# Two routed stages rewritten: rows gathered by a token table, and a feed-forward that computes routed tiles in place of all experts

## The chip, the cores and the metric

The kernel runs on one core of a Trainium2 chip. The metric is device time in microseconds for one execution of the whole program; lower is better.

## The reference, cut to what matters

The program is a chain of eight residual layers on x of 4 x 256 tokens (1024 rows) with 256 columns, in float32: linear attention, mixture of experts (MoE), gated convolution scan, the same MoE again, softmax attention, an attention plus routed feed-forward block, delta attention, and that block again. The change touches the MoE and the feed-forward of the block.

```python
def _L0_ffn_ref(hidden_states, w_gate, w1, w3, w2):      # 8 experts, top 2, 256 -> 512 -> 256
    logits = SOFTCAP * jnp.tanh((x @ w_gate) / SOFTCAP)
    probs = jax.nn.softmax(logits, axis=-1)
    _, idx = jax.lax.top_k(probs, TOPK)
    weights = probs * jax.nn.one_hot(idx, E, dtype=probs.dtype).sum(-2)
    for e in range(E):
        h = jax.nn.silu(x @ w1[e]) * (x @ w3[e])
        out = out + h @ w2[e] * weights[:, e:e + 1]
...
# L1_ffn, after its attention: 8 experts of 176 hidden columns, top 2, and a shared one of 704
    h = _rms(x, w_ln2)
    top_w, top_i = jax.lax.top_k(jax.nn.softmax(h @ w_router), TOP_K)
    y = jnp.einsum('eti,eih->eth', jax.nn.silu(g) * u, w_down_e)
    routed = jnp.einsum('eth,te->th', y, combine)
    sh = jax.nn.silu(h @ w_sh_gate) * (h @ w_sh_up) @ w_sh_down
    x = x + (routed + sh * jax.nn.sigmoid(h @ w_sh_eg))
```

## The kernel before, in words

The 1024 rows lie in SBUF as 8 tiles of 128 rows (`X`). Each layer is a stage: every engine has its own queue of instructions, waits on semaphores order them across engines, and all engines meet at a barrier at the stage's end. A helper, `Norm`, normalises the rows, and TensorE turns them into `XT` (columns on partitions); it begins with 16 turns of the identity.

`moe` (line 461) runs twice. TensorE multiplies `XT` by the router (line 571), VectorE makes the softmax and the top-2 (line 444 on), TensorE counts by prefix sums (lines 577 to 580) which place each of the 2048 (token, choice) pairs has when pairs are sorted by expert and each expert's part is padded to whole tiles of 128: 23 tiles at most (`where`, line 712). GpSimd then scatters the normed rows, each with its row number and weight, into the DRAM array `slots` by 16 indirect DMAs (line 551), SyncE reads the 23 tiles back into `XS` in five groups (line 527), and TensorE loads the expert of every tile into 23 registers (line 583). Per tile TensorE turns the rows (line 592), multiplies with the gate weights (line 600) and the up weights (line 609), turns the hidden columns (line 619) and multiplies down (line 628), in fp32 and interleaved over neighbouring tiles. ScalarE takes the silu and scales the answer, and GpSimd adds it to the rows of `sums` in DRAM by an accumulating indirect DMA (line 561), each after the one before has landed.

`routed_ffn` (line 1381) runs twice. It treats the eight experts and the shared one as one dense layer of 17 tiles of 128 hidden columns over all 1024 tokens. Weights and activations are split into a high and a low part in fp32r (ScalarE casts the high part, lines 1602, 1618 and 1625; GpSimd subtracts for the low part, lines 1495, 1504 and 1506), and three products of parts replace one fp32 product. Per tile there are 24 up matmuls (line 1541) and 12 down matmuls (line 1556) of 512 columns. VectorE multiplies the hidden values by a token's weight for the expert, read from `CB`, into which SyncE spreads the weights by way of DRAM. The router (line 1520), softmax and top-2 stand ahead of the tiles on TensorE's path. At the end ScalarE copies the sums out of PSUM, TensorE turns them into rows (line 1575), VectorE adds them to `X` (line 1675), and GpSimd has added the input `XN` to `X` (line 1510).

## Time and profile before

| what | value |
|---|---|
| median of 3 runs | 2632.03 us (2627.54 to 2634.01) |
| the profiled execution's own time | 2635.1 us |
| its span, first to last instruction | 2633.0 us |
| mean granted TensorE clock | 0.857 |
| TensorE matmul busy | 2078.7 us, 79% |
| VectorE, ScalarE, GpSimd busy | 58%, 45%, 40% |
| `routed_ffn`, first and last instruction, first use | 814.2 to 989.1 us |
| the same, second use | 2453.7 to 2627.0 us |

The profile is one execution. PE is TensorE, DVE VectorE, ACT ScalarE, POOL GpSimd, SP SyncE. The granted clock is 1.00 at the upper of TensorE's two levels (2.4 GHz) and 0.50 at the lower (1.2 GHz). In timelines and chains the first number is the start in microseconds and the second the length; "x4" counts merged instructions, and the bracket names how long the engine was idle before and what released it. A matmul's shown length includes its way through the array, so successive ones overlap and the pace is read from the starts.

### The profile page before, as it was taken

How to read it: one execution, taken by the hardware profiler on the slowest of the kernel's cores; microseconds unless marked ns; L12 is line 12 of the kernel's file. 1: busy time of each engine (PE TensorE's matmuls, PEld its weight loads, DVE VectorE, ACT ScalarE, POOL GpSimd, SP SyncE). 2: the span in 40 equal slices, each digit the busy share in tenths (PEclk: the TensorE clock that was granted, in tenths of full speed). 3: DMA queues.
4: the chain of work that ended last, by engine and by line, in shares of the span. 5: the costliest groups of instructions: out<-in, count | busy, mean ns of one | idle time of the engine just before them, and what ended most of it. 6: DMA issues, size and time to landing. Idle time of an engine off the chain costs nothing. (4 is left out here: it accounts for less than half of the span.)

```text
span 2633.0 us, 45240 instructions
## 1 busy us (share of the span) xinstructions
PE 2078.7 (79%) x16876; PEld 1605.9 (61%) x16888; DVE 1525.1 (58%) x3266; ACT 1180.3 (45%) x2905; POOL 1044.7 (40%) x965
## 2 busy tenths in 40 slices
PE   8497438978887995967798577976789676779798
PEld 5365225646565874756587466865668665546686
DVE  2222642236675335787876876868778678357432
ACT  3211421126364333853566545655556555236433
POOL 0222012220002542586535864368623767100254
PEclk9698768989998997967799588996789777989799
DMA  8422013210003303321322213222122221120430
GB/s 288 132 24 48 9 39 71 25 44 2 23 2 97 142 0 70 106 73 33 113 80 78 69 50 100 89 63 81 57 89 81 67 69 65 37 55 2 126 113 16
DMA packets 138317, 179.47 MB, mean 68 GB/s; under 512 B 62048, under 2 KB 114544, under 8 KB 132992
## 3 DMA queue, kind: packets, MB, share of 16 engines
q1 hardware_dynamic: 129952, 166.46, 20.4%
q0 software_dynamic: 8160, 10.26, 2.5%
q8 instruction: 131, 2.15, 0.3%
q14 instruction: 74, 0.61, 0.1%
HBM read 154.52 MB, written 22.17 MB: 67 GB/s over the span
## 5 line engine op out<-in xcount | busy, mean ns | idle before, releaser
L2695 DVE SCALAR_TENSOR_TENSOR XT<-M_delta,CW_delta,XT 128x256 f32<-128x256 f32 x576 | 249.0, 495 | 67.7 <-ACT M_delta L2475 39.7
L2146 PE MATMUL PS<-XP_delta,X 128*128 128x268 f32 (+1 forms) x1024 | 247.2, 395 | 19.8 <-DMA X<-in_L_attn_b_heads 15.6
L2146 PEld LDWEIGHTS PS<-XP_delta,X 128*128 128x128 f32 x1024 | 196.0, 193 | 71.8 <-DMA X<-in_L_attn_b_heads 19.8
L1541 PE MATMUL PS<-XP_rffn,UW_rffn 128*128 128x512 f32 x816 | 195.3, 396 | 4.6 <-POOL UW_rffn L1495 4.6
L1541 PEld LDWEIGHTS PS<-XP_rffn,UW_rffn 128*128 128x128 f32 x816 | 156.4, 192 | 38.4 <-issue 5.4
L1273 ACT ACTIVATE PR_attn<-PS,NM_attn 128x256 f32<-128x256 f32 (+1 forms) x384 | 130.8, 448 | 103.5 <-DVE NM_attn L1343 103.5
L1495 POOL TENSOR_TENSOR UW_rffn<-W_rffn,UW_rffn 128x512 fp32r<-128x512 f32 x34 | 43.7, 1286 | 301.5 <-ACT UW_rffn L1602 301.5
L561 POOL DMA_INDIRECT sums<-XS_moe,token_moe x46 | 71.7, 1559 | 221.4 <-ACT XS_moe L661 207.0
L2613 ACT ACTIVATE S_delta<-S_delta,AO_delta 128x128 f32<-128x128 f32 x512 | 159.5, 393 | 0.0
L1663 DVE TENSOR_TENSOR SU_rffn<-PS,CB_rffn 128x512 f32<-128x512 f32 x68 | 47.0, 691 | 179.4 <-PE PS L1541 157.0
L2177 PE MATMUL PS<-KQ_delta,TR_delta 128*128 128x64 f32 x1024 | 133.8, 275 | 9.6 <-ACT TR_delta L2540 8.4
L1504 POOL TENSOR_TENSOR HP_rffn<-HF_rffn,HP_rffn 128x512 fp32r<-128x512 f32 x68 | 92.3, 1377 | 116.1 <-ACT HP_rffn L1625 116.1
L2177 PEld LDWEIGHTS PS<-KQ_delta,TR_delta 128*128 128x128 f32 x1024 | 126.4, 194 | 16.1 <-ACT TR_delta L2540 12.4
L1343 DVE TENSOR_REDUCE NM_attn<-PS 128x4 f32<-128x512 f32 (+1 forms) x144 | 94.9, 684 | 47.0 <-PE PS L1155 47.0
L2268 PE MATMUL PS<-GN_delta,TR_delta 32*128 32x64 f32 x1536 | 91.0, 407 | 37.2 <-ACT TR_delta L2619 37.2
L2268 PEld LDWEIGHTS PS<-GN_delta,TR_delta 32*128 32x128 f32 x1536 | 83.6, 308 | 53.5 <-issue 53.5
L1974 POOL TENSOR_SCALAR XT<-M_delta,CW_delta,CB_delta 128x256 f32<-128x256 f32 x64 | 53.0, 829 | 156.1 <-ACT M_delta L2475 156.1
L1613 ACT ACTIVATE SG_rffn<-PS 128x512 f32<-128x512 f32 x68 | 40.7, 598 | 156.6 <-PE PS L1541 156.6
L2473 ACT ACTIVATE XT<-PS,CB_delta,CW_delta 128x256 f32<-128x256 f32 x128 | 72.3, 565 | 84.2 <-PE PS L2146 82.4
L733 DVE COPY HT_moe<-PS 128x512 f32<-128x512 f32 x46 | 31.8, 692 | 134.7 <-PE PS L619 134.7
L2062 POOL TENSOR_TENSOR DD_delta<-DD_delta,A_delta 128x128 f32<-128x128 f32 (+2 forms) x96 | 90.9, 947 | 46.7 <-ACT A_delta L2567 39.5
L1556 PE MATMUL PS<-HP_rffn,DW_rffn 128*128 128x512 f32 x408 | 101.4, 399 | 3.9 <-POOL DW_rffn L1506 3.9
(459 smaller groups left out, 5259.5 us busy)
## 6 DMA issues: line engine op xcount, KB each, us to landing
M_delta<-gram_delta SPq DMA_DIRECT2D x32, 1280.0 KB, 6.0
X<-in_L_attn_b_heads SPq DMA_DIRECT2D x64, 512.0 KB, 3.5
EW<-in_L_ffn_w SPq DMA_DIRECT2D x24, 512.0 KB, 10.0
CB_rffn<-routes_rffn SPq DMA_DIRECT2D x20, 512.0 KB, 21.9
XN<-in_L_attn_b_outs SPq DMA_DIRECT2D x16, 512.0 KB, 3.7
F_delta<-in_L_attn_b_outs SPq DMA_DIRECT2D x4, 2048.0 KB, 9.5
W_rffn<-in_L_ffn_tiles SPq DMA_DIRECT2D x4, 1536.0 KB, 11.5
slots<-pad SPq DMA_DIRECT2D x2, 2967.0 KB, 14.1
```

The lines of the kernel that those rows point to most:

```text
L1273: last = nc.scalar.activation(PR[:, u % (2 * ROWS), j * w:(j + 1) * w], PS[:, r, j * w:(j + 1) * w], ACT.Exp, bias=NM[:, u % (2 * ROWS), j ...
L1343: nc.vector.tensor_reduce(NM[:, u % (2 * ROWS), 0:per], PS[:, r, :].rearrange("p (h j) -> p h j", h=per), AX.X, ALU.max, negate=True).then ...
L1504: nc.gpsimd.tensor_tensor(HP[1][:, r, x], HF[:, n, :], HP[0][:, r, x], ALU.subtract).then_inc(hl_d, 1)
L1541: last = nc.tensor.matmul(PS[:, 4 + 2 * n + q, :], UW[qw][:, r, (q * KD + k) * P:(q * KD + k + 1) * P], XP[qx][:, k, n * NB:(n + 1) * NB], ...
L1556: last = nc.tensor.matmul(PS[:, n * KD + q, :], DW[qw][:, r, q * P:(q + 1) * P], HP[qx][:, r, n * NB:(n + 1) * NB], start=start and step == 0,
L2062: last = nc.gpsimd.tensor_tensor(dd[:, :, :, tri(u - 1) + 1:tri(u)], dd[:, :, :, tri(u):tri(u + 1)], av[:, :, :, u:u + 1].broadcast_to([P, ...
L2146: last = nc.tensor.matmul(PS[:, 1 + i, 0:B * (WIN - halo)], WH[:, r, i, k, :], XP[:, k, :, n * BT + halo:n * BT + WIN], start=(k == 0), st ...
L2177: last = nc.tensor.matmul(PS[:, 5 * (g % 2), i * 2 * OC:(i + 1) * 2 * OC].rearrange("p (q t) -> p q t", q=2), TR[:, g % 3, i * P:(i + 1) * ...
L2268: last = nc.tensor.matmul(PS[:, 1 + k, at], NEW[rows, i], GN[rows, BLOCKS.index((s, jj + 1)), at], start=s == 0 and i == 0, stop=s == jj a ...
L2473: nc.scalar.activation(TMP[:, r, i], PS[:, 1 + i, 0:B * WIN].rearrange("p (b t) -> p b t", b=B)[:, :, TAPS - 1:], ACT.Identity, bias=CB[:, ...
L2613: done = nc.scalar.activation(S[:, lane, :], S[:, lane, :], ACT.Copy, scale=AO[:, lane:lane + 1])
L2695: nc.vector.scalar_tensor_tensor(TMP[:, r, i], RAW[:, r, i, :, tau:tau + BT], CW[:, i, h, tau:tau + 1], TMP[:, r, i], ALU.mult, ALU.add).t ...
```

## The change

In `moe` the rows are no longer scattered. SyncE writes the normed rows to DRAM once (`rows`). VectorE splits each pair's place into tile and lane (`at_least`, `tiles_up`, `lo`), builds a one-hot matrix of lanes per pair column (`spread`) and the values to be spread (`entry`: row number and, for `moe`, weight), and 16 fp32 matmuls sum them to a table: for each of 23 tiles and 128 lanes the token and its share. GpSimd then gathers each tile's rows by an indirect DMA, six tiles ahead. The experts of eight tiles are packed in one word, so three register loads and shifts replace 23 loads. TensorE turns the identity 20 times behind the ranks and 24 times ahead of the tiles. The filling of `slots` falls away.

In `routed_ffn` only the shared expert stays dense: 6 tiles of 128 hidden columns, split in fp32r as before, computed for the first 512 tokens before the routed part and for the other 512 after it. The routed part is 23 tiles of 128 gathered rows against one expert each, in fp32: two matmuls of 352 columns (gate and up), two turns of 88 hidden columns, two matmuls of 256 columns, and the turn of the gathered rows. Answers are written to DRAM, and 16 indirect DMAs gather them back by slot; VectorE adds them to `X` times their weight, adds the shared rows times their gate straight from PSUM, and adds `XN` to `X`. All weights of the shared part are split in the first half, up to three tiles ahead; GpSimd splits the first.

The new class `Routing`, which both stages use:

```diff
+class Routing:
...
+    def table(self, pe, spread):
+
+        nc, PS = self.core.nc, self.core.PS
+        w = (1 + self.weighted) * self.TILES
+        pe.wait_ge(self.entry_d, 1)
+        for j in range(2 * NT):
+            pe.wait_ge(self.spread_d, j // NT + 1)
+            last = nc.tensor.matmul(PS[:, 6, P:P + w], spread[:, j], self.entry[:, j].rearrange("p x t -> p (x t)"),
+                                    start=j == 0, stop=j == 2 * NT - 1)
+        last.then_inc(self.table_mm, 1)
+
+    def warm(self, bank, times):
+        nc = self.core.nc
+        for i in range(times):
+            nc.tensor.transpose(self.core.PS[:, bank, 0:P], self.core.ident[:], self.core.ident[:])
+
+    def experts(self, pe):
+
+        pe.wait_ge(self.owner_d, 1)
+        words = [pe.value_load(self.owner[0:1, w:w + 1], min_val=0, max_val=E ** 8 - 1) for w in range(3)]
+        return [pe.snap((words[t // 8] >> (3 * (t % 8))) & (E - 1)) for t in range(self.TILES)]
...
+        c.then(nc.vector.tensor_tensor(self.at_least, by_slot(self.where).broadcast_to([P, 2 * NT, t + 1]),
+                                       self.tile_at[:].unsqueeze(1).broadcast_to([P, 2 * NT, t + 1]), ALU.is_ge))
+        c.then(nc.vector.tensor_reduce(self.tiles_up[:], self.at_least, AX.X, ALU.add))
+        c.then(nc.vector.scalar_tensor_tensor(self.lo[:], self.tiles_up[:], -float(P), self.where[:], ALU.mult, ALU.add))
+
+    def spread(self, dve, spread, half):
+        nc = self.core.nc
+        h = slice(half * NT, (half + 1) * NT)
+        nc.vector.tensor_tensor(spread[:, h], self.lane[:].unsqueeze(1).broadcast_to([P, NT, P]),
+                                self.lo[:, h].unsqueeze(2).broadcast_to([P, NT, P]), ALU.is_equal).then_inc(self.spread_d, 1)
+
+    def entries(self, dve, c):
+        nc, t = self.core.nc, self.TILES
+        over = lambda x: x.unsqueeze(2).broadcast_to([P, 2 * NT, t])
+        nc.vector.scalar_tensor_tensor(self.value[:].rearrange("p (r i) -> p r i", r=2), self.lo[:].rearrange("p (r i) -> p r i", r=2),
+                                       -1.0, self.row[:].unsqueeze(1).broadcast_to([P, 2, NT]), ALU.mult, ALU.add)
+        c.then(nc.vector.tensor_tensor(self.in_tile, self.at_least[:, :, 0:t], self.at_least[:, :, 1:t + 1], ALU.subtract))
+        last = nc.vector.tensor_tensor(self.entry[:, :, 0], self.in_tile, over(self.value[:]), ALU.mult)
```

`moe`, on SyncE, GpSimd, TensorE and VectorE in turn:

```diff
+            norm.rows_ready(sp)
+            sp.dma_start(rows, XN[:]).then_inc(rows_out, 16)
             sp.wait_ge(g_in, 16)
-            sp.wait_ge(placed, 32 * NT * (layer_no + 1))
-            for i in range(len(GROUPS) - 1):
-                at = slice(GROUPS[i], GROUPS[i + 1])
-                sp.dma_start(XS[:, at], slots[:, at]).then_inc(x_in[i], 16)
...
+            routing.constants(pool)
+            pool.wait_ge(core.zeroed, 32)
+            pool.wait_ge(rows_out, 16)
+            pool.wait_ge(routing.token_d, 1)
+            for t in range(AHEAD):
+                gather(t)
...
+                if t + AHEAD < TILES:
+                    gather(t + AHEAD)
...
-            e = [pe.value_load(owner[0:1, t:t + 1], min_val=0, max_val=E - 1) for t in range(TILES)]
+            routing.ranks(pe)
+            routing.warm(4, 20)
+            routing.table(pe, spread)
+            e = routing.experts(pe)
+            routing.warm(4, 24)
...
-            nc.scalar.copy(XW[:, 0, :, 0:D], XN[:])
-            nc.scalar.copy(XW[:, 1, :, 0:D], XN[:]).then_inc(rows_d, 1)
...
+            routing.choose(dve, c, prob)
+            routing.place(dve, c)
+            routing.spread(dve, spread, 0)
+            routing.entries(dve, c)
+            routing.spread(dve, spread, 1)
+            routing.owners(dve, c)
+            routing.tokens(dve, c)
```

`routed_ffn`, SyncE and GpSimd:

```diff
+            norm.rows_ready(sp)
+            sp.dma_start(rows.rearrange("(i p) d -> p i d", p=P), G[:, 0]).then_inc(rows_out, 16)
+            sp.dma_start(EWR[:], a["L1_ffn_experts"]).then_inc(experts_in, 16)
+            for t in range(TILES):
+                sp.wait_ge(y_ev, t + 1)
+                sp.dma_start(answers[t * P:(t + 1) * P], XS[:, t]).then_inc(y_out, 16)
...
+            routing.constants(pool)
+            pool.wait_ge(first_in, 16)
+            nc.gpsimd.tensor_copy(UW[0][:, 0], W[:, 0, 0:UP]).then_inc(uh_d, 1)
+            up_low(0)
+            up_low(1)
+            down_low(0)
+            up_low(2)
+            for m in range(ST - 1):
+                hidden_low(m)
+                if m + 1 < ST:
+                    down_low(m + 1)
+                if m + 3 < ST:
+                    up_low(m + 3)
+            pool.wait_ge(rows_out, 16)
+            pool.wait_ge(routing.token_d, 1)
+            for t in range(3):
+                gather(t)
+            for t in range(3, TILES):
+                gather(t)
+            pool.wait_ge(routing.slot_d, 1)
+            pool.wait_ge(y_out, 16 * TILES)
+            for i in range(NT):
+                for r in range(2):
+                    nc.gpsimd.indirect_dma_start(
+                        G[:, r, i], None, answers,
+                        bass.IndirectOffsetOnAxis(ap=routing.slot[:, r, i:i + 1], axis=0)).then_inc(returned[i], 16)
```

`routed_ffn`, TensorE's order:

```diff
+            up(0, 0)
...
+            up(0, 1)
+            up(0, 2)
+            down(0, 0)
+            pe.wait_ge(log_d, 1)
+            routing.ranks(pe)
+            up(0, 3)
+            down(0, 1)
+            up(0, 4)
+            down(0, 2)
+            up(0, 5)
+            routing.table(pe, spread)
+            down(0, 3)
+            down(0, 4)
+            down(0, 5)
+            e = routing.experts(pe)
+            pe.wait_ge(h_d, ST)
+            pe.wait_ge(experts_in, 16)
+            pe.wait_ge(routing.token_d, 1)
+            for t in range(3):
+                turn(t)
+            pe.wait_ge(yt_ev, KD)
+            for t in range(TILES):
+                gate_up(t)
+                if t >= 1:
+                    turn_hidden(t - 1)
+                if t + 3 < TILES:
+                    turn(t + 3)
+                if t >= 2:
+                    answer(t - 2)
+            turn_hidden(TILES - 1)
+            answer(TILES - 2)
+            answer(TILES - 1)
+            up(1, 0)
+            pe.wait_ge(xk_d, TILES)
+            shared_rows(0, 6)
+            up(1, 1)
+            up(1, 2)
+            for m in range(ST):
+                down(1, m)
+                if m + 3 < ST:
+                    up(1, m + 3)
+            pe.wait_ge(h_d, 2 * ST)
+            shared_rows(1, 2)
```

`routed_ffn`, VectorE's order around the routed tiles:

```diff
+            routing.choose(dve, c, prob)
+            product(1)
+            product(2)
+            routing.place(dve, c)
+            routing.entries(dve, c)
+            product(3)
+            routing.spread(dve, spread, 0)
+            product(4)
+            routing.spread(dve, spread, 1)
+            nc.vector.tensor_copy(routing.slot[:].rearrange("p r i -> p (r i)"), routing.where[:]).then_inc(routing.slot_d, 1)
+            routing.owners(dve, c)
+            product(5)
+            low(5)
+            routing.tokens(dve, c)
...
+            c.then(nc.vector.tensor_tensor(X[:], X[:], XN[:], ALU.add))
+            j = 0
+            for x in range(ST, 2 * ST):
+                product(x)
+                low(x)
+                if x == ST:
+                    shared(0, 6)
+                for _ in range(2 * (0, 1, 1, 2, 1, 2)[x - ST]):
+                    routed(j)
+                    j += 1
+            routed(14)
+            routed(15)
+            shared(1, 2)
```

## Rows read from the trace of the kernel before

**Rows 1.** Page, busy time and share of the span of each engine, instructions
```profile
PE 2078.7 (79%) x16876; PEld 1605.9 (61%) x16888; DVE 1525.1 (58%) x3266; ACT 1180.3 (45%) x2905; POOL 1044.7 (40%) x965
```

**Rows 2.** Timeline, first use of `moe`: start us, us, engine, line
```profile
69.33 4.22 PE L571 MATMUL PS<-WG_moe,XT 128*128 128x8 f32 x32 [0.72 <-DVE XT L253]
...
81.74 0.29 DVE L712 TENSOR_REDUCE where_moe<-chosen_moe 128x16 f32<-128x128 f32 x1
...
82.55 1.24 POOL L551 DMA_INDIRECT slots<-XW_moe,slot_moe  x1 [19.48 <-DVE slot_moe L713]
...
101.78 0.96 POOL L551 DMA_INDIRECT slots<-XW_moe,slot_moe  x1 [0.30 <-issue]
...
106.63 0.66 PE L592 MATMUL PS<-ident,XS_moe 128*128 128x128 f32 x2 [26.93 <-DMA XS_moe<-slots]
...
108.35 3.62 PE L600 MATMUL PS<-EW,XK_moe 128*128 x4
```

**Rows 3.** Timeline of TensorE, second use of `moe`, tiles in steady state
```profile
434.78 1.88 PE L600 MATMUL PS<-EW,XK_moe 128*128 x4
...
438.65 0.38 PE L592 MATMUL PS<-ident,XS_moe 128*128 128x128 f32 x2
438.87 1.89 PE L628 MATMUL PS<-EW,HT_moe 128*128 x8
440.60 1.88 PE L600 MATMUL PS<-EW,XK_moe 128*128 x4
```

**Rows 4.** Windows: stretch, length, busy per engine, granted clock, DMA share, GB/s
```profile
72.00:74.00 2.00, 1.56 (x10) 1.46 (x9) 0.00 (x0) 1.98 (x2) 0.00 (x0) 0.59 0.00 0
106.60:113.20 6.60, 5.96 (x10) 2.80 (x11) 0.98 (x4) 0.60 (x1) 0.00 (x0) 0.50 1.05 350
412.00:539.00 127.00, 127.00 (x480) 78.55 (x479) 37.78 (x69) 23.09 (x43) 32.74 (x21) 1.00 0.20 23
852.00:878.00 26.00, 26.00 (x116) 21.50 (x115) 9.00 (x13) 10.54 (x20) 15.18 (x14) 1.00 1.02 344
2476.80:2482.00 5.20, 5.20 (x12) 4.09 (x13) 0.00 (x0) 0.32 (x1) 5.20 (x2) 0.50 0.48 117
2619.00:2620.00 1.00, 1.00 (x4) 0.71 (x4) 0.00 (x0) 0.00 (x0) 0.00 (x0) 0.50 0.00 0
```

**Rows 5.** Chain of waits, second use of `routed_ffn`: start us, us, engine, line
```profile
2462.97 5.05 PE PS L1520 x32
...
2493.34 5.44 PE PS L1541 x24
2498.78 2.72 PE PS L1556 x12
...
2617.69 4.59 PE PS L1556 x12
...
2626.33 0.66 DVE X L1675 x2
```

**Rows 6.** Timeline, start of `routed_ffn`: first use's router, second use's split
```profile
823.23 6.97 PE L1520 MATMUL PS<-WG_rffn,XT 128*128 128x9 f32 x32 [0.82 <-DVE XT L250]
...
2464.97 2.29 DVE L1643 TENSOR_TENSOR XP_rffn<-XT,XP_rffn 128x2048 fp32r<-128x2048 f32 x1 [2.02 <-ACT XP_rffn L1584]
```

**Rows 7.** Groups of instructions, `routed_ffn`: busy us, mean ns of one
```profile
L1504 POOL TENSOR_TENSOR HP_rffn<-HF_rffn,HP_rffn 128x512 fp32r<-128x512 f32 x68 | 92.3, 1377 | 116.1 <-ACT HP_rffn L1625 116.1
...
L1669 DVE TENSOR_TENSOR HF_rffn<-SG_rffn,SU_rffn 128x512 f32<-128x512 f32 x68 | 47.7, 702 | 6.5 <-DVE SU_rffn L1663 0.4
```

**Rows 8.** DMA issues: count, KB each, median us from issue to landing
```profile
sums<-XS_moe,token_moe POOLq DMA_INDIRECT x46, 3.8
...
XS_moe<-slots SPq DMA_DIRECT2D x2, 129.0 KB, 2.2
```

**Rows 9.** Timeline of the delta stage, GpSimd beside VectorE
```profile
1131.26 2.89 POOL L2099 TENSOR_TENSOR M_delta<-M_delta,DD_delta 128x1280 f32<-128x1280 f32 x1
...
1132.54 2.17 DVE L2726 TENSOR_TENSOR PS<-F_delta,DC_delta 128x512 f32<-128x512 f32 x1
```

More of the change, by code:

```diff
@@ L676, in _ @@
             c = Chain(dve, chain_v)
[L677 to L682 removed]
+            routing.tables(dve, c)
             dve.wait_ge(tanh_d, 1)
@@ L1439, in arrived @@
-    def arrived(engine, sems, count, m):
-        if m in GROUPS:
-            engine.wait_ge(sems[GROUPS.index(m)], count(GROUPS.index(m)))
-    def tiles(engine, body, ahead):
-        starts = [g - ahead for g in GROUPS[:-1]]
-        m = 0
-        while m < TILES:
-            end = min([g for g in starts if g > m] + [TILES - 1 if m < TILES - 1 else TILES])
-            if m % 2 == 1 and m not in starts and (end - m) // 2 >= 2:
-                with engine.Fori(0, (end - m) // 2) as j:
-                    body(2 * j + m, 1)
-                    body(2 * j + m + 1, 0)
-                m += (end - m) // 2 * 2
-            else:
-                body(m, m % 2)
-                m += 1
+    up_mm, silu_d, h_d, dn_mm, yt_ev, row_mm = (s.sem(n) for n in ("up_mm", "silu_d", "h_d", "dn_mm", "yt_ev", "row_mm"))
@@ L1459, in routed_ffn @@
+    token = routing.token
+    half = lambda n: slice(n * NB, (n + 1) * NB)
     with nc.Block() as block:
@@ new lines, in down @@
+            def down(n, m):
+                x = n * ST + m
+                if n == 0:
+                    pe.wait_ge(dh_d, m + 1)
+                    pe.wait_ge(dl_d, m + 1)
+                if x == ST:
+                    pe.wait_ge(y_ev, TILES)
+                pe.wait_ge(hh_d, x + 1)
+                pe.wait_ge(hl_d, x + 1)
+                for q in range(KD):
+                    for step, (qw, qx) in enumerate(PASSES):
+                        last = nc.tensor.matmul(PS[:, q, :], DW[qw][:, m, q * P:(q + 1) * P], HP[qx][:, x % 3],
+                                                start=m == 0 and step == 0, stop=m == ST - 1 and step == 2)
+                last.then_inc(dn_mm, 1)
@@ new lines, in gate_up @@
+            def gate_up(t):
+                pe.wait_ge(xk_d, t + 1)
+                if t >= 2:
+                    pe.wait_ge(hr_d, t - 1)
+                for k in range(KD):
+                    last = nc.tensor.matmul(PS[:, 2 + t % 2, 0:2 * I], XK[:, t % 4, k],
+                                            EWR[:, bass.ds(e[t], 1), k * 2 * I:(k + 1) * 2 * I].rearrange("p o n -> p (o n)"),
+                                            start=(k == 0), stop=(k == KD - 1))
+                last.then_inc(gu_mm, 1)
@@ L1620, in hidden @@
[L1620 to L1633 removed]
+            down_high(1)
@@ L1637, in _, with shared @@
+            def shared(n, bank):
+                for i in range(4):
+                    dve.wait_ge(row_mm, 2 * n + i // 2 + 1)
+                    c.then(nc.vector.scalar_tensor_tensor(X[:, 4 * n + i, :], PS[:, bank + i // 2, (i % 2) * D:(i % 2 + 1) * D],
+                                                          gate[:, 4 * n + i], X[:, 4 * n + i, :], ALU.mult, ALU.add))
             norm.vector(dve)
             c = Chain(dve, chain_v)
-            for e in range(E):
-                last = nc.vector.memset(rank[:, e:e + 1], float(E - e))
@@ L1641, in _ @@
-            c.then(last)
             dve.wait_ge(xh_d, 1)
-            nc.vector.tensor_tensor(XP[1][:], XT[:], XP[0][:], ALU.subtract).then_inc(xl_d, 1)
+            nc.vector.tensor_tensor(XP[1][:, :, half(0)], XT[:, :, half(0)], XP[0][:, :, half(0)], ALU.subtract).then_inc(xl_d, 1)
+            routing.tables(dve, c)
+            product(0)
             dve.wait_ge(log_d, 1)
@@ new lines, in _ @@
+            product(4)
[5 more added lines that the diff above has]
+            routing.tokens(dve, c)
+            dve.wait_ge(xh_d, 2)
+            nc.vector.tensor_tensor(XP[1][:, :, half(1)], XT[:, :, half(1)], XP[0][:, :, half(1)], ALU.subtract).then_inc(xl_d, 1)
+            for t in range(3):
+                columns(t)
```

682 lines of the change are left out of this document (361 added, 321 removed).

## The prediction

> **What bounds the kernel now.** The page comes first: of a span of 2633.0 us TensorE is busy 79% and no engine is full all through [rows 1], so an edit is worth what its own stage loses. The change rewrites two stages, each used twice: the mixture of experts (`moe`) and the routed feed-forward (`routed_ffn`). Their timelines come next.
>
> In `moe` the reader is to see an empty TensorE. `where` is ready at 82.03 us, GpSimd issues 16 scatters into `slots` from 82.55 to 102.74, 1.28 apart, SyncE reads the tiles back, and TensorE turns the first tile (L592) at 106.63 after 26.93 us idle [rows 2]. It then runs at half clock until 113.2 (granted 0.50, the 1.2 GHz level), so four L600 matmuls take 3.62 us, not 1.88 [rows 2 to 4]. From then on a tile costs 5.82 us (L600 at 434.78, again at 440.60), TensorE never idle at clock 1.00 [rows 3, 4]: the loop is TensorE's.
>
> In `routed_ffn` the chain of waits is TensorE too: 17 tiles of 5.44 us (L1541, 24 matmuls) plus 2.72 (L1556, 12), 0.227 us for one of 512 fp32r columns [rows 5]. From its turned input (start of L1520) to its end the second use lasts from 2462.97 to 2626.99, 164.0 us; the first has the same tiles and a router of 6.97 instead of 5.05 us, so about 166 [rows 5, 6].
>
> **The change, part by part.** A routed tile's fp32 prices come from the `moe` loop [rows 3]: eight passes of 256 columns (L628) take 1.73 us from their start to the next group's, two transposes (L592) 0.22. An fp32 matmul is two passes, so n columns cost 1.69n ns. VectorE takes 0.29 us for 128 elements a row and 0.70 for 512 [rows 2, 7]: 1.07 ns per element more.
>
> `moe`, per layer. Removed: the scatter, the read-back, 20 of 23 register loads. Added on VectorE behind `where` (82.03): two operations of 384 elements 1.1, `lo` 0.2, half the spread (1024 elements) 1.24, three for the entries 1.9, the other half 1.24. The entries end near 86.5. TensorE then sums 16 fp32 matmuls, 32 short passes; the router's 32 took 4.22 us near full clock and 6.97 mostly at half [rows 2, 6], I take 5.5, between them. Tokens 0.6: 92.6. The gather issues in 1.24 us and lands like the smallest read of a tile, 2.2 us for 129 KB [rows 2, 8]: 96.1. But three register loads stand in TensorE's queue (23 fitted between 83 and 106.6, so at most 1.03 each) and 24 turns of the identity, 0.11 each as L592's, twice that at half clock: 2.6 to 5.3. The first turn comes between 96.1 and 102.5. I take 98, as loads can hardly cost their bound: 8.6 us earlier. The half clock costs 3.3 now (6.6 us at half speed); the turned identities stand in front, so 2 of it come back. **10.6 per layer, 21 in all** (ends 4 and 13 per layer). What is queued behind the gathers on GpSimd: the accumulating scatters. Each has one gather of 1.28 in front and lands in 3.8 [rows 2, 8], together 5.1 of the tile's 5.82: hidden, by 0.7 us. SyncE's write of 1 MB of rows starts with the normed rows, 20 us ahead of the tokens: hidden. ScalarE's two dropped copies stood beside the router: nothing.
>
> `routed_ffn`, per use, on TensorE from the turned input:
> - split of the input's first half: half of the cast (2.0, from 2462.97 to the subtract's start) and of the subtract (2.29) [rows 6], 2.3 with waits;
> - first up tile, 12 matmuls, 2.72 at full clock; the tiles start at 0.50 now [rows 4], so 5.4;
> - router 4.2 (5.05 and 6.97 now, standing first);
> - the rest of the first shared half, 5 x 2.72 + 6 x 1.36 = 21.8;
> - ranks, and the wait for product 1, which stands on VectorE behind the top-2: 1.5. From router to `picked` are some 20 operations, 7 to 8 us; TensorE has 6.8 of tiles meanwhile;
> - table, 32 short passes, 4.2;
> - clock: it falls to 0.59 in 72 to 74 us, while the router's short passes still run, and behind the wait ahead of the last down tiles it is 0.50 and the 12 matmuls take 4.59 instead of 2.72 [rows 4, 5]. Two such stretches, behind router and table, 2 x 1.7 = 3.4;
> - register loads and shifts, 2.5 (0 to 3.1 as above). The first gather lands meanwhile;
> - 23 tiles of 2 x 352 columns (1.19), 2 x 256 (0.86) and four transposes (0.44): 2.49 each, 57.3, plus 1.5 to drain. VectorE has 0.43 + 0.43 + 0.34 a tile, ScalarE two operations of that size, gathers come every 1.28: all beside TensorE. Without that cover the tile would cost what the slowest of them costs;
> - second half, 24.5, plus 0.9 for eight transposes;
> - tail as now, 2622.28 to 2626.99: 4.7 [rows 5].
>
> Sum 134.2. SyncE's queue brings 0.39, 1.97 and 4.98 MB of weights and writes 1 MB of rows: 8.4 MB at 344 GB/s (the old stage's best [rows 4]) is 24 us, and the loop starts some 60 us into the stage: hidden. The 16 gathers of answers start when the last of 23 stores has landed, 3 us behind the loop, issue for 20.5 and land 2.2 later: 25.7, beside 25.4 of shared tiles. They just hide; the residual adds on VectorE wait if not. The sum X + XN on VectorE (2048 elements, 2.3) hides behind an up tile.
>
> **Where rule and row meet.** In the delta stage a VectorE operation with two SBUF inputs of 512 elements (L2726; L1669 of the same shape takes 0.70) takes 2.17 us, as GpSimd's L2099 runs from 1131.26 to 1134.15 [rows 7, 9]. The new first half puts some twenty such operations (top-2, places, spread) beside GpSimd's 20 us (six tiles of 1280 columns at L1504's 1.38 per 512 [rows 7]), and they gate product 3, so up tile 5. Not held they cost 0; held by every GpSimd operation beside top-2 (2) and beside places and entries (6.8), plus the clock behind such a wait (3), 12. I take 6, the middle, since GpSimd too waits for products. In the second half the answer gathers meet 0.7 + 2 x 0.43 a tile of such operations: 0 to 7, I take 2. The Trainium skill (SBUF — State Buffer, "Who interferes with whom") says that the ports which the two engines share are an exclusive lock, and that a VectorE instruction with two SBUF inputs contends with a GpSimd instruction that reads SBUF; the trace agrees with 2.17 against 0.70.
>
> New stage 142.2: saved 21.8 and 23.8, **46**. With `moe` 67: 2635.1, the profiled execution's own time, becomes 2568. The median of the three runs is 3.1 below that execution: **2565**.
>
> **Rivals.**
> - *VectorE held by GpSimd at every turn*: 12 and 7 in place of 6 and 2, and one more slow stretch of 1.7. The stage is 154.9, 20 saved in both, 2591; 2604 if `moe` gives 4 per layer. For it: L2726. Against: GpSimd is idle 40% of that half. 0.13.
> - *Gathers paced by their landing*, the slower side. At 3.8 each [rows 8] the routed loop costs 23 x 1.31 = 30 more, the answers 16 x 2.5 = 40, and `moe` (3.8 + 3.8 against 5.82) 17 x 1.8 = 30, in both uses 200: 2765. It decides from a pace of 2.6, where these terms eat the 67. Against: 16 scatters of that shape went out every 1.28 and had landed before 106.63 [rows 2]; those with 3.8 wait for each other by the program. 0.04.
> - *Half clock in the routed loop*: 2 x 57 more, 2679. Against: the same mix holds 1.00 in `moe` [rows 4]. 0.03.
> - *Experts' weights late*: 8.4 MB at 117 GB/s (a slow stretch of the old stage [rows 4]) take 72 us, 12 late, 2 x 12: 2589. 0.04.
> - *The change fails in its word*, the turned identities leave the clock low: 2 x 2, inside the range, with the forecast.
> - *All gaps filled*: no hold, no slow stretch, `moe` at 13: 2 x (8 + 3.4) + 5 less, 2537. 0.08.
> - My sum: 0.68.
>
> **Numbers.** A measurement of this kernel can tell about 0.3%, 8 us. The likeliest time is 2565. Low 2530: the best case without register loads (2 x 2.5) is 2532, and runs lie 2 to 4 apart. High 2607: the held case at 2604 plus 3. Outside stay slow gathers and half clock, both slower: 0.07. Within 8 us of 2632 lie only the tails of held and late: 0.02. Faster: 0.91.
>
> **What would show it.** The first turn of a `moe` tile 16 us behind `where` or less, at clock 1.00 within 3 us; 2.5 us per routed tile with TensorE unbroken; 24.5 us for the second shared half; VectorE's two-SBUF operations of the first half near 0.25 (not held) or 1 (held); answers landed ahead of the last down tile. Wrong if a routed tile costs over 2.6 us, if TensorE stands over 8 us in the first half, or if the stage's end waits for answers.

## The result, and the profile after

The kernel after takes 2606.41 us (median of 4 runs, 2597.30 to 2610.01), the kernel before beside it 2631.03 (2627.54 to 2634.01): a ratio of 0.990, with a 95% interval of 0.987 to 0.993. It is faster by 25 us, less than 1%, where 67 were forecast. The profiled execution took 2610.01 us, its span is 2608.0. The page's busy line shows little of it: TensorE's busy time fell by 5 us [rows 1].

```profile
PE 2073.7 (80%) x16868; PEld 1595.9 (61%) x16880; DVE 1560.9 (60%) x3372; ACT 1137.3 (44%) x2861; POOL 1014.1 (39%) x1015
```

SyncE's marks split the gain by stage. Its first transfer of `moe` is `WG`, its last `X` from `sums`; the routed stage runs from the first load to the next stage's first transfer or the store of the output. The timeline of SyncE, of before and of after:

```profile
62.02 0.37 SPq L520 DMA_DIRECT2D WG_moe<-in_L_ffn_w_gate  x1
...
251.32 0.36 SPq L533 DMA_DIRECT2D X<-sums  x1
...
2453.72 0.37 SPq L200 DMA_DIRECT2D n_scratch_rffn<-in_L_ffn_w_ln  x1
...
2627.84 0.39 SPq L158 DMA_DIRECT2D out_dram<-X  x1
```

```profile
63.19 0.37 SPq L675 DMA_DIRECT2D WG_moe<-in_L_ffn_w_gate  x1
...
240.33 0.36 SPq L682 DMA_DIRECT2D X<-sums  x1
...
2426.24 0.43 SPq L192 DMA_DIRECT2D n_scratch_rffn<-in_L_ffn_w_ln  x1
...
2602.86 0.39 SPq L150 DMA_DIRECT2D out_dram<-X  x1
```

`moe` went from 189.3 to 177.1 us, 12.2 less (the second use likewise, 189.5 to 176.7). The first routed stage went from 175.7 to 170.6 us, where 23.8 were forecast as saved, the second from 174.1 to 176.6: it saved nothing, where 21.8 were forecast. These marks are of one execution each, and the same code differs between runs: in the runs below that leave `moe` as it is in the kernel after, its stage took 176.2 to 180.4 us.

In `moe` the timeline of TensorE answers to [rows 2]: the table (L545) near half clock (granted 0.56 in 86 to 94), 24 turns of the identity (L552), the first turn of gathered rows at 98.44 in place of 106.63, and the first gate matmuls at full clock (1.00 in 98.4 to 103.4), 1.92 us in place of 3.62.

```profile
86.91 7.06 PE L545 MATMUL PS<-room_moe,spread_moe 128*128 128x46 f32 x32 [2.62 <-DVE room_moe L613]
93.76 4.47 PE L552 MATMUL PS<-ident 128*128 128x128 f32 x24
98.44 0.41 PE L729 MATMUL PS<-ident,XS_moe 128*128 128x128 f32 x2 [0.21 <-DMA XS_moe<-rows,token_moe]
...
99.80 1.92 PE L737 MATMUL PS<-EW,XK_moe 128*128 x4
...
103.48 1.88 PE L737 MATMUL PS<-EW,XK_moe 128*128 x4
```

In the routed loop the tiles run as forecast once they run, 2.49 us each (gate matmuls at 2515.62 and 2518.11). But the first five take from 2482.44 to 2512.46, 30.0 us and not 12.5. TensorE's timeline (L1672 turns the hidden values of a tile, L1662 is its gate and up), one line of VectorE's, then ScalarE's and GpSimd's:

```profile
2482.44 1.45 PE L1662 MATMUL PS<-EWR_rffn,XK_rffn 128*128 x4 [0.25 <-issue]
...
2488.88 1.03 PE L1682 MATMUL PS<-EWR_rffn,HT_rffn 88*128 x4
...
2500.35 0.65 PE L1672 MATMUL PS<-ident,HR_rffn 128*88 128x128 f32 x2 [9.26 <-DVE HR_rffn L1887]
...
2512.46 2.02 PE L1662 MATMUL PS<-EWR_rffn,XK_rffn 128*128 x4
...
2515.62 1.35 PE L1662 MATMUL PS<-EWR_rffn,XK_rffn 128*128 x4
...
2518.11 1.35 PE L1662 MATMUL PS<-EWR_rffn,XK_rffn 128*128 x4
```

```profile
2499.96 0.33 DVE L1887 TENSOR_TENSOR HR_rffn<-SR_rffn,PS 128x176 f32<-128x176 f32 x1
```

```profile
2492.62 0.32 ACT L1801 ACTIVATE SR_rffn<-PS 128x176 f32<-128x176 f32 x1 [6.98 <-remote]
2508.72 0.37 ACT L1764 COPY XS_rffn<-PS 128x256 f32<-128x256 f32 x1 [15.78 <-remote]
...
2585.54 0.60 ACT L1754 ACTIVATE SG_rffn<-PS 128x512 f32<-128x512 f32 x1 [14.03 <-remote]
```

```profile
2476.09 1.32 POOL L1569 DMA_INDIRECT XS_rffn<-rows_rffn,token_rffn  x1 [3.15 <-DVE token_rffn L633]
2477.72 0.95 POOL L1569 DMA_INDIRECT XS_rffn<-rows_rffn,token_rffn  x1 [0.30 <-issue]
...
2503.98 0.95 POOL L1569 DMA_INDIRECT XS_rffn<-rows_rffn,token_rffn  x1 [0.30 <-issue]
```

TensorE issues the answer of the first tile (L1682) at 2488.88, but ScalarE copies it out (L1764) only at 2508.72, after 15.78 us in which the profile knows no releaser ("remote"): some 19 us lie between the end of the matmuls and the copy. The same happens in the second half, 14.03 us to 2585.54. Both stretches begin inside an unbroken string of indirect gathers on GpSimd, 1.25 us apart, and end 3 to 4 us behind it: 23 for the tiles (2476.09 to 2504.93), 16 for the answers (2562.83 to 2582.51). The halt begins some 11 us into the first string and 10 us into the second. VectorE's releases still reach TensorE at once inside the string: a product (L1887) from 2499.96 to 2500.29 lets TensorE turn at 2500.35. Windows of the string and of the loop behind it show how little was done in the first, at a DMA share of only 0.30:

```profile
2486.00:2510.00 24.00, 8.74 (x31) 5.57 (x30) 3.17 (x9) 1.40 (x5) 14.35 (x16) 0.72 0.30 90
2512.46:2555.10 42.64, 42.64 (x202) 32.13 (x201) 16.27 (x49) 11.71 (x34) 0.00 (x0) 0.98 0.15 53
```

### The profile page after: what moved, and what is told of

Read it like the earlier page. It is cut to its first block and busy times, and to the rows that moved or that the text cites. A ratio compares the mean times of both kernels' runs of the same rounds, so it can differ in the third digit from the quotient of the medians.

```text
span 2608.0 us, 45595 instructions
## 1 busy us (share of the span) xinstructions
PE 2073.7 (80%) x16868; PEld 1595.9 (61%) x16880; DVE 1560.9 (60%) x3372; ACT 1137.3 (44%) x2861; POOL 1014.1 (39%) x1015
## 5 line engine op out<-in xcount | busy, mean ns | idle before, releaser
L2403 PE MATMUL PS<-KQ_delta,TR_delta 128*128 128x64 f32 x1024 | 140.0, 283 | 8.4 <-ACT TR_delta L2766 7.6
L2403 PEld LDWEIGHTS PS<-KQ_delta,TR_delta 128*128 128x128 f32 x1024 | 132.9, 203 | 15.1 <-ACT TR_delta L2766 12.0
L1442 DVE TENSOR_REDUCE NM_attn<-PS 128x4 f32<-128x512 f32 (+1 forms) x144 | 94.7, 682 | 47.3 <-PE PS L1254 47.3
L2938 DVE COPY TR_delta<-PS 128x512 f32<-128x512 f32 x64 | 44.1, 690 | 110.7 <-PE PS L2393 110.7
L1269 PE MATMUL PS<-ident,PR_attn 128*128 128x128 f32 x576 | 87.1, 286 | 10.5 <-DVE PT_attn L1448 9.2
L1618 PE MATMUL PS<-XP_rffn,UW_rffn 128*128 128x512 f32 x288 | 80.2, 435 | 18.3 <-DVE HF_rffn L1818 10.9
L2325 POOL TENSOR_TENSOR M_delta<-M_delta,DD_delta 128x1280 f32<-128x1280 f32 x32 | 93.2, 2912 | 1.9
L795 ACT ACTIVATE XS_moe<-PS,share_moe 128x256 f32<-128x256 f32 x46 | 21.8, 473 | 159.1 <-PE PS L765 159.1
L2213 POOL TENSOR_TENSOR RT_delta<-RT_delta,LN_delta 128x4 f32<-128x4 f32 x32 | 33.4, 1045 | 142.5 <-DVE RT_delta L3058 142.5
```

The costliest lines, as they stand in the source:

```text
L1269: last = nc.tensor.transpose(PS[:, 4 + r % 2, i * P:(i + 1) * P], PR[:, u % (2 * ROWS), i * P:(i + 1) * P], core.ident[:])
L1442: nc.vector.tensor_reduce(NM[:, u % (2 * ROWS), 0:per], PS[:, r, :].rearrange("p (h j) -> p h j", h=per), AX.X, ALU.max, negate=True).then ...
L1618: last = nc.tensor.matmul(PS[:, 2 + 2 * (m % 2) + q, :], UW[qw][:, m, (q * KD + k) * P:(q * KD + k + 1) * P], XP[qx][:, k, half(n)], start ...
L2325: nc.gpsimd.tensor_tensor(q, q, by_h(DD[:]), ALU.mult).then_inc(mq_d, 1)
L2403: last = nc.tensor.matmul(PS[:, 5 * (g % 2), i * 2 * OC:(i + 1) * 2 * OC].rearrange("p (q t) -> p q t", q=2), TR[:, g % 3, i * P:(i + 1) * ...
```

## The experiments

**Theory A**: GpSimd's string of gathers holds up the releases (semaphore increments) of the other engines, TensorE's first, until the string is over. **Rivals**: B, the gathers' landing or the ports that GpSimd shares with VectorE; C, start-up of the unrolled loop; later, within A, that instructions and not releases are late, and whether the string's length or its spacing decides.

**1. The loop's gathers paced.**

```diff
             for t in range(3, TILES):
+                if t >= 6:
+                    pool.wait_ge(xk_d, t - 5)
                 gather(t)
```

> Gather t of the routed loop (t from 6 on) waits until VectorE has taken the columns of tile t-6, so that GpSimd issues one gather per tile and not 23 in a row; the 16 answer gathers of the second half stay in one string. Theory A (a long unbroken string of gathers holds up the releases that ScalarE and VectorE wait for, from about the ninth gather until some 4 us behind the last): the first four tiles of the second loop take about 10 us (4 x 2.49) and not the 27.6 us that lie between 2482.4 and 2510, so about 17 us less in each of the two routed stages and a median near 2606 - 35 = 2571 us; the halt in the second half stays. Rival B (the stall comes from the gathers' own landing or from locked ports, whatever their spacing): later gathers change nothing or make it worse, 2600 to 2615 us. Rival C (the stall is start-up of the unrolled loop, its first pass over its instructions): the same 17 us stay in the first tiles, 2606 us.

2571.98 us (2569.99 to 2579.16), ratio 0.978 (0.976 to 0.980). A: 34 us less than after. In the second stage one halt of ScalarE of over 2 us is left in the loop, 5.52 us to 2475.08, while the first eleven gathers still come in a row (2460.13 to 2473.96); the profile names TensorE's matmuls L1664 as releaser, but those had started at 2469.47. Two are left in the second half, where the answers still come in a string. ScalarE's timeline:

```profile
2475.08 0.32 ACT L1803 ACTIVATE SR_rffn<-PS 128x176 f32<-128x176 f32 x1 [5.52 <-PE PS L1664]
...
2546.83 0.60 ACT L1756 ACTIVATE SG_rffn<-PS 128x512 f32<-128x512 f32 x1 [4.55 <-remote]
...
2553.96 0.60 ACT L1756 ACTIVATE SG_rffn<-PS 128x512 f32<-128x512 f32 x1 [5.09 <-remote]
```

**2. The answers paced as well**, in pairs, from the second pair on each behind one of five up pieces or two down pieces.

```diff
             for i in range(NT):
+                if i:
+                    pool.wait_ge(*ahead[i])
                 for r in range(2):
```

> As the paced loop, and the answer gathers of the second half come in pairs, each pair behind a step of the second half (six gate-and-up pieces, two down pieces) and not 16 in a row. Theory A: the 14 us halt of ScalarE behind 2571 us goes as well, and with it TensorE's 8.1 us of idle time and the half clock behind it (2584 to 2592): about 10 us less per stage than the paced loop alone, near 2571 - 20 = 2551 us, at most some 2 us per stage being lost by the last pair coming later. Rival B or C: as the kernel after, 2600 to 2615 us.

2562.35 us (2557.92 to 2571.72), ratio 0.974 (0.971 to 0.977): another 10 us, half of what was expected. In the chain of waits a piece of 4.98 us of "another core or an unknown queue" stays at the loop's start (eleven gathers still came in a row), and a halt of ScalarE of 2.96 us in the second half, where the first six answers still came 1.25 us apart. B, as a stall whatever the spacing, and C fall: nothing but the moments of the gathers was changed.

**3. `moe` alone**: the changed `moe` with the routed stage of before.

> The changed mixture stage with the routed stage of before. The trace of after has the stage's first gate tile of each layer 11 us (tile 2) earlier than before, so 20 to 24 us less than before in all: 2607 to 2611 us, a ratio of about 0.991. By theory A that is the whole of the change's gain, and the routed stage's part of it is within 3 us of nothing. If the rival holds that the mixture stage gave its gain back at its end (the adds paced by the scatter), the ratio is 0.996 or more.

2612.07 us (2607.32 to 2620.25), ratio 0.992 (0.990 to 0.994), 20 us below before. So `moe` holds nearly all of the 25 us. Between this median and that of the kernel after lie 6 us, which is what the routed stage can have given in two uses; by the marks of this run the routed stage of before took 170.0 and 176.2 us, as long as that of after (170.6 and 176.6), so that a gain of the routed stage isn't shown.

**4. What is held: a handshake beside a string.** The stages of the loop are replaced by nine short ones (the expectation says what runs in them; nothing of the model is computed).

> Nothing is computed: X is loaded and stored, and between them nine short stages run a handshake of two engines (TensorE writes PSUM, ScalarE or VectorE copies it out, two deep), alone, beside a string of 23 gathers of 128 rows on GpSimd, beside 23 plain transfers of 128 KB issued by GpSimd or by SyncE, and beside gathers paced by the handshake. Theory A1 (TensorE's releases are held up by the string): the handshake TensorE to ScalarE runs at the speed of the lone one for the first 8 gathers or so and then halts, by several us at a time until the string ends; TensorE to VectorE too; VectorE to ScalarE does not; the paced string does not. Theory A2 (instructions are not supplied while the string runs): all three pairs halt alike. Rival B (locked ports): VectorE's copies get longer, and nobody halts. Whether plain transfers from GpSimd halt it tells if it is the indirect form; SyncE's should not.

ScalarE copies what TensorE wrote, and GpSimd sends 23 gathers from 33.84 on. ScalarE's timeline, first at the lone pace, then in the string's last part, and GpSimd's last gather:

```profile
36.61 0.27 ACT L3225 COPY RHS_gather<-PS 128x128 f32<-128x128 f32 x1 [0.45 <-PE PS L3204]
37.04 0.27 ACT L3225 COPY RHS_gather<-PS 128x128 f32<-128x128 f32 x1 [0.17 <-PE PS L3204]
...
52.23 0.27 ACT L3225 COPY RHS_gather<-PS 128x128 f32<-128x128 f32 x1 [2.54 <-DMA rows<-pad]
...
63.44 0.27 ACT L3225 COPY RHS_gather<-PS 128x128 f32<-128x128 f32 x1 [3.93 <-DMA rows<-pad]
```

```profile
61.51 0.94 POOL L3191 DMA_INDIRECT XS_gather<-rows,index  x1 [0.30 <-issue]
```

The halts begin at 47.3, 13 us into the string, grow to 3.93 us and end at 66.3. TensorE to VectorE shows the same (up to 3.91 us). Where a release comes only every 3.43 us (four matmuls of 512 columns behind each), the first late one came some 20 us into the string, and ScalarE then waited 5.27 and 9.58 us in place of 3.17. 23 plain transfers of as many bytes from GpSimd (214 GB/s, more than twice the string's rate) and 23 from SyncE halt nobody, nor do gathers paced at 2.9 us. So neither the number of transfers nor their bytes suffice, which points to the indirect form; but the plain strings were issued in 12.3 and 12.1 us, about when the halts began beside the gathers, so a longer plain string isn't excluded. VectorE to ScalarE did not halt, but there the string was slower, 1.58 us apart, so that phase decides nothing.

**5. Releases, instructions, rows or spacing.**

> Nothing is computed; eight more short stages. In the first probe the string of 23 gathers at 1.25 us held up TensorE's releases to ScalarE and VectorE from about 13 us on, VectorE's to ScalarE not at all, but there the gathers came 1.58 us apart; plain transfers held up nothing. Here: (1) ScalarE writes PSUM and VectorE copies it out, neither sharing GpSimd's ports: if the gathers then come 1.25 us apart and nobody halts, it is TensorE alone that is held; if both halt, it was the spacing that saved the first probe. (2, 3) 60 matmuls of 512 columns with one release at the end, alone and beside the string: if only the release waits, the total grows by at most some 4 us; if the matmuls themselves are starved, by 10 us or more. (4) TensorE issues pieces that release ScalarE each and wait for nothing: the releases should come in order, some 3 to 4 us apart once the string is 13 us old, and all at once behind it. (5) gathers of 64 rows: if rows in flight decide, no halt or a later one; if the count of gathers does, the same. (6 to 8) one, two or three small fills between gathers, so that they come some 1.5, 1.75 and 2.0 us apart: the theory of a backlog has a spacing from which no halt is seen; by the first probe it lies at or under 2.9 us.

TensorE's timeline of four stages: 60 matmuls of 512 columns with one release at their end, alone (50.35) and beside the string (105.23); pieces that release ScalarE and wait for nothing (from 157.92); gathers 1.48 us apart (352.81).

```profile
50.35 53.57 PE L3210 MATMUL PS<-X,ident 128*128 128x512 f32 x120 [50.35 <-PEq L120]
105.23 51.74 PE L3210 MATMUL PS<-X,ident 128*128 128x512 f32 x120 [1.32 <-PEq L120]
157.92 9.84 PE L3210 MATMUL PS<-X,ident 128*128 128x128 f32 x86 [0.94 <-PEq L120]
168.40 0.61 PE L3210 MATMUL PS<-X,ident 128*128 128x128 f32 x4 [0.64 <-issue]
...
352.81 56.53 PE L3210 MATMUL PS<-X,ident 128*128 128x128 f32 x240 [0.94 <-PEq L120]
```

Matmuls without releases run as fast beside the string (51.74 us) as alone (53.57): neither the array nor the supply of instructions is held at that rate. With a release behind each piece (0.45 us) ScalarE's idle times of 1.2 us begin some 4 us into the string. TensorE itself stands still time and again from 167.76 to 190.93 though its program waits for nothing, and ScalarE gets its releases 2 to 8 us apart, then eight at once behind the string, so TensorE had run eight pieces ahead of the releases that arrived. That the held releases are what stops TensorE there is likely, not shown: its instructions are also denser in this stage than in the other.

```profile
181.84 0.20 ACT L3232 COPY RHS_free<-X 128x16 f32<-128x16 f32 x1 [5.45 <-DMA rows<-pad]
189.54 0.20 ACT L3232 COPY RHS_free<-X 128x16 f32<-128x16 f32 x1 [7.50 <-DMA rows<-pad]
190.97 0.94 ACT L3232 COPY RHS_free<-X 128x16 f32<-128x16 f32 x8 [1.23 <-DMA rows<-pad]
```

ScalarE to VectorE halts too at 1.25 us, though later (20 us into the string) and by 1.1 us at most. So ScalarE's releases wait too, TensorE's most, and TensorE is not alone held. A late release of VectorE is seen in no run: in this stage ScalarE goes on within 0.04 us of VectorE's copy (33.33 to 33.36). Gathers of 64 rows, 1.20 us apart, halt as those of 128 do (4.64 us at most): rows don't decide. Gathers 1.34 us apart halt by 1 to 1.9 us; at 1.48 and 1.62 TensorE's stream has no gap. For 23 gathers there is a spacing, between 1.34 and 1.48 us, from which the string is harmless.

**6. Pacing by the gate matmuls**: as 2, with `if t >= 5: pool.wait_ge(gu_mm, t - 4)`, so that only five gathers come in a row.

> As the paced loop with paced pairs, but gather t (t from 5 on) waits for TensorE's gate matmuls of tile t-5+1, not for VectorE's columns of tile t-6, so that only five gathers come in a row and the rest at the loop's own pace. The string theory: the halt of 5.0 us that is left at the loop's start in that version shrinks to 0 to 2 us, 3 to 5 us per stage, near 2562 - 8 = 2554 us. If the first gathers' halt comes from something else (the first tiles themselves): 2562 us as it was.

2555.88 us (2551.74 to 2561.07), ratio 0.973 (0.970 to 0.975). No halt is left in the loop, one of 2.80 us in the second half. The second routed stage takes 146.6 us by the marks of SyncE's timeline, the first 142.8:

```profile
2398.30 0.43 SPq L192 DMA_DIRECT2D n_scratch_rffn<-in_L_ffn_w_ln  x1
...
2544.87 0.39 SPq L150 DMA_DIRECT2D out_dram<-X  x1
```

**7. Single answers**: as 6, each answer behind a step of its own.

> As the version paced by the gate, and the 16 answer gathers are issued one by one, each behind a step of the second half (about 1.6 us apart), not in pairs 1.25 us apart. The string theory: the 3.0 and 2.6 us that ScalarE still stood still in the second half go, 2 to 5 us per stage, so 2545 to 2552 us; if the halt needs only a mean rate and not a string, the same as in pairs, 2554 us; a last answer that comes too late would show at the stage's end as up to 2 us each.

2552.17 us (2548.58 to 2555.67), ratio 0.970 (0.968 to 0.972): the fastest kernel of this study, though it can't be told from 6. Its halts did not go: nearly all of the waits were met at once, 15 of the 16 gathers came 1.31 us apart on average (2515.79 to 2534.08), and ScalarE stood still in the second half for 4.55 and 3.77 us. So its lead over 6 doesn't come from where it was sought.

**8. Spacing alone**: nothing waits, four fills of one column ahead of each gather of both strings, from the loop's fourth on.

```diff
             for t in range(3, TILES):
+                for j in range(4):
+                    nc.gpsimd.memset(FILL[:, 4 * (t) + j], 0.0)
                 gather(t)
```

> The kernel after, with four fills of one column (GpSimd, some 0.1 us each) ahead of every gather of the two strings of the routed stage, from the fourth gather of the loop on and ahead of every answer; no wait is added and no order changed, only the spacing grows from 1.25 us to something between 1.5 and 1.75 us. The backlog theory (a release queues behind gathers that come closer than about 1.4 us; the second probe saw halts at 1.19 to 1.34 us and none at 1.48 and 1.62): both halts go in both stages, the tiles run at 2.49 us from the first one on, and the median falls from 2606 to 2545 to 2560 us. If it is the number of gathers ahead of the work, and not their spacing, that counts: a halt that lasts as long as the string, now longer, so 2606 us or more.

2597.84 us (2595.26 to 2603.23), ratio 0.988 (0.985 to 0.990). The edit did not reach its spacing: the four fills took 0.2 us together and moved the gathers from 1.25 to 1.30 us apart, and the halts stayed, broken into shorter ones (7.21 us at most in the loop, 10.14 in the second half).

**9. Spacing alone, wider**: two fills of 128 columns ahead of the same gathers, each waited for by GpSimd itself.

```diff
+                for _ in range(2):
+                    apart.then(nc.gpsimd.memset(FILL[:], 0.0))
                 gather(t)
```

> The four fills of one column moved the gathers from 1.25 only to 1.30 us apart, so that version did not try its question. Here two fills of 128 columns, each waited for, stand ahead of every gather of both strings (from the fourth of the loop on), which puts them 1.6 to 1.8 us apart; no wait on another engine, no order changed. The backlog theory: both halts go in both stages (the first tiles of the loop at 2.49 us, no idle ScalarE of over 3 us in the second half) and the median is 2540 to 2560 us. If the halts come from any unbroken string, whatever its spacing: they last as long as the strings, 37 and 26 us, and the median stays over 2590 us.

2565.49 us (2555.43 to 2572.82), ratio 0.976 (0.974 to 0.978). GpSimd's gathers of the two versions, then windows of the wide one over the loop's first part, its rest, and the second half:

```profile
2484.94 0.95 POOL L1570 DMA_INDIRECT XS_rffn<-rows_rffn,token_rffn  x1 [0.15 <-issue]
...
2486.23 0.95 POOL L1570 DMA_INDIRECT XS_rffn<-rows_rffn,token_rffn  x1 [0.15 <-issue]
```

```profile
2462.06 0.95 POOL L1570 DMA_INDIRECT XS_rffn<-rows_rffn,token_rffn  x1 [0.27 <-POOL FILL_rffn L1593]
...
2463.76 0.95 POOL L1570 DMA_INDIRECT XS_rffn<-rows_rffn,token_rffn  x1 [0.27 <-POOL FILL_rffn L1593]
```

```profile
2451.00:2470.00 19.00, 17.50 (x81) 12.36 (x82) 7.87 (x23) 4.71 (x14) 15.38 (x35) 1.00 0.34 106
2470.00:2508.00 38.00, 38.00 (x183) 28.68 (x182) 14.42 (x44) 10.65 (x31) 12.20 (x27) 1.00 0.29 90
2511.00:2541.00 30.00, 26.76 (x124) 21.27 (x122) 16.36 (x30) 8.47 (x15) 22.04 (x46) 1.00 0.25 71
```

At 1.70 us no "remote" halt of 1.9 us or more is left in either stage, and the clock stays at 1.00. In the second half VectorE now waits for answers (2.39 us at 2530.10), which come later, and ScalarE for VectorE (3.23 us at 2531.88). The number of gathers and their order are the same, and in the probe the fills were not waited for, so it is the spacing. Median and profiled execution (2555.43 us) lie 10 us apart here; the stage itself takes 151.1 us in place of 176.6.

**10. Gate pacing with spaced answers**: the loop of 6, the fills of 8 and then of 9 ahead of the answers.

> The loop's gathers paced by the gate matmuls, and the answer gathers kept apart by four fills each. The version with single answers still has halts of 5.1 and 4.3 us in its second half, since its waits are met at once and the gathers come 1.25 us apart all the same. The backlog theory: these 9 us go, less 1 to 3 us for answers that end later, 5 to 8 us per stage: 2552 - 13 = 2539 us, between 2535 and 2548. If halts stay in the second half, 2552 us.

> The loop's gathers paced by the gate matmuls, the answer gathers 1.6 to 1.8 us apart by two waited fills each. The backlog theory: no halt in the loop nor in the second half; the last answer is issued some 26 us behind the first, a little behind the second half's last matmul, so 1 to 3 us per stage at the end: 2540 to 2550 us, as fast as the version with single answers or faster. If a halt of over 4 us stays in the second half: 2550 to 2560 us, and spacing is not all of it.

With the fills of 8 2565.84 us (2559.80 to 2574.18), ratio 0.977 (0.973 to 0.980), and a halt of 8.79 us stays; with those of 9 2559.50 us (2552.19 to 2562.40), ratio 0.973 (0.970 to 0.975), and none does. It is no faster than 7: the last answer is issued at 2542.38, 26.6 us behind the first (2515.82), and the end waits for it (VectorE idle for 2.89 and 2.69 us before its last two pairs of sums). What the halts cost is then paid in spacing. Whether 1.5 us for the answers would do better wasn't tried.

**11. Without the turns of the identity** in `moe` (both `routing.warm` calls left out).

> The kernel after without the 20 turns of the identity ahead of the table and the 24 behind the register loads, in both mixture stages. If the turns bring the clock back, as the prediction holds, the first gate and up matmuls run at half clock without them (3.3 us more in the first tile) and the table as it did with them (7.06 us, half clock): 2 to 4 us per stage more, 2611 to 2614 us. If they do nothing, or cost as much as they bring, 2604 to 2608 us.

2613.90 us (2608.51 to 2616.77), ratio 0.993 (0.991 to 0.995). Its interval overlaps that of the kernel after, and its stages (179.2 and 179.5 us) lie among the 176.2 to 180.4 us of runs with the turns, so neither tells what the turns are worth. TensorE's timeline does:

```profile
85.54 7.06 PE L545 MATMUL PS<-room_moe,spread_moe 128*128 128x46 f32 x32 [6.36 <-DVE room_moe L613]
96.99 0.66 PE L727 MATMUL PS<-ident,XS_moe 128*128 128x128 f32 x2 [4.39 <-DMA XS_moe<-rows,token_moe]
...
98.71 3.62 PE L735 MATMUL PS<-EW,XK_moe 128*128 x4
...
104.39 1.88 PE L735 MATMUL PS<-EW,XK_moe 128*128 x4
```

The first gate matmuls fall to half clock (granted 0.52 in 97 to 103; 3.62 us, against 1.92 at 99.80 above). From the start of the table to the second tile's gate it is 18.85 us, 16.57 with the turns (86.91 to 103.48): 2.3 us per stage. The table takes 7.06 us with and without the 20 turns ahead of it, so what is gained came from the 24.

## Why the prediction was wrong

- **`moe`, 10.6 per stage.** Right: 12.2 and 12.7 by the marks, 9 where the stage took 180.4, 20 us in the run with `moe` alone against 21. The first turn was forecast for 98 and came at 98.44 (the stage began 1.2 us later here), though in another way: the table took 7.06 us and not 5.5, since it ran near half clock, and register loads and turns took less than their bounds.
- **Routed stage, first half.** From the turned input (2436.37) to the first gathered turn (2480.75) 44.4 us, where the terms add to 51.3 with 6 for held ports: 7 too dear. First up tile 4.50 against 5.4, router 4.57 against 4.2, table 4.14 against 4.2. The ports: the same VectorE operation (L440) takes 0.97 us beside a GpSimd subtract and 0.23 without.

```profile
2452.72 0.97 DVE L440 TENSOR_TENSOR top_eq_rffn<-prob_rffn,top_m_rffn 128x64 f32<-128x64 f32 x1
...
2455.01 0.23 DVE L440 TENSOR_TENSOR top_eq_rffn<-top_rest_rffn,top_m_rffn 128x64 f32<-128x64 f32 x1
```

  Eight such operations together took 4.3 us more than their shortest kind (L440 0.74, L571 0.43, L584 0.56, L587 0.74, L592 0.49, L597 0.38, L623 0.57, L602 0.37), on a path that had room. By the Trainium skill (SBUF — State Buffer, "Who interferes with whom") a VectorE instruction with two SBUF inputs contends with a GpSimd instruction that reads SBUF, for ports that are an exclusive lock; the trace agrees (0.97 against 0.23).
- **The tile, 2.49 us.** Right to the digit.
- **The step that failed**: "gathers come every 1.28: all beside TensorE", and of the answers "They just hide". From the first gathered turn to the last sum the forecast has 57.3 + 1.5 + 24.5 + 0.9 + 4.7 + 2 = 90.9 us; the kernel after took 120.7 (2480.75 to 2601.43), the version paced by the gate 92.0 (2451.43 to 2543.43). The cover was counted as free because the gathers use another engine and another queue. But a string of gathers 1.25 us apart holds the releases by which TensorE's results reach ScalarE and VectorE, and the unrolled loop has several per tile. Of the prediction's own signs one showed it: "TensorE unbroken" in the loop did not come (idle for 9.26 us before 2500.35). By the marks the halts cost 27.8 us in the first use (170.6 against 142.8) and 30.0 in the second (176.6 against 146.6); the medians of after and of that version differ by 50.5.
- **Why the rows did not show it.** The 16 scatters of before came about as close, 1.28 us apart by [rows 2], but TensorE sat idle for 26.93 us beside them [rows 2] and had no release to send. That cover was taken from a stretch in which there was nothing to disturb.
- **The rivals.** "Gathers paced by their landing" had the right place and the wrong mechanism: in the halts TensorE waits for VectorE's products (L1887) and not for a gather, and slowing the gathers down is the cure. VectorE held, half clock in the loop, and late experts' weights did not decide. The clock did fall (0.72 in 2486 to 2510), but as a consequence of the halt: without one it is 1.00 (the windows of 9). With most of the halts taken away the five versions that pace or widely space both strings take 2552 to 2565 us, at or below the forecast of 2565. That they come out below fits the first half, which was priced 7 us too high per use: without the halts the sum was somewhat too high, and not right term by term.
- **The range** (2530 to 2607) just held the result (2606.41), by the bound of a rival that did not happen: that is luck.

What stays open: where in the chip the releases wait. The runs show which ones are late, from which spacing on, and that rows don't decide; they don't show the path that releases and gathers share, nor whether a plain string of more than 12 us would do the same. The Trainium skill (DMA: Bandwidth & Descriptors, "SWDGE vs HWDGE vs iDMA") names, as interference with transfers that GpSimd issues, that VectorE in its 2-port mode locks GpSimd out of the memory of their descriptors. The probe's gathers beside VectorE's copies fit that (1.28 us against 0.95); the halts are an effect in the other direction.

## What to carry to other kernels

Before counting indirect DMAs on GpSimd as hidden, look whether they come as an unbroken string while other engines hand results to each other; if so, pace them by the consumer (with a wait on the loop's own progress the tiles kept their 2.49 us) or keep them apart (1.48 us was enough in the probe, 1.70 in the kernel). In a profile the sign is an engine idle for microseconds behind "remote", or "another core or an unknown queue" in the chain, with the awaited instruction long issued; the profile can also name the right releaser for a halt (the 5.52 us in experiment 1), so compare when that one ended. Cover is evidence only if the engines that it covers for were at work in the rows it was taken from.

## What the runs showed that was not expected

- TensorE's releases are held by 23 gathers 1.25 us apart, and ScalarE stands still for up to 15.8 us; in the kernel and the handshake from 10 to 13 us into the string, from 4 us where a release comes every 0.45 us, from 20 us where one comes every 3.43; none at 1.48, 1.62 and 1.70 us; 64 rows per gather are no better than 128.
- TensorE can stand still without a wait in its program, while its releases are held (167.76 to 190.93 in the second probe).
- 23 plain transfers of 128 KB from GpSimd, issued in 12.3 us at 214 GB/s, hold up nothing in that time.
- A VectorE copy from SBUF to SBUF beside the string lengthens each gather from 0.95 to 1.28 us.
